# Dense chunks begun inside both entries, a top-2 search within layer 1's entry, and dense outputs ahead of unit scaling

**Trace summary.** How to read it: one execution, slowest core, us unless ns; L and a number is a source line. 1 busy time by engine, 2 the same in 40 slices (tenths; PEclk the granted TensorE clock), 3 DMA queues, 4 the chain that set the end, 5 groups by cost and what they waited for, 6 DMA issues and landing times.

```text
span 721.7 us, 12795 instructions
## 1 busy us (share of the span) xinstructions
PE 688.9 (95%) x3711; PEld 564.4 (78%) x3712; DVE 340.9 (47%) x898; ACT 167.9 (23%) x371; POOL 177.7 (25%) x235
## 2 busy tenths in 40 slices
PE   7989999799999999989989998997999999999997
PEld 6875788699999995656578855677999999997656
DVE  6784783364444444044467766203344444342063
ACT  1444222212222220211316642100111111111120
POOL 0760574050000004740003322770000000001770
PEclk9997999999999999999999989999999999999999
DMA  9999442542222214894020063221222222221361
GB/s 325 396 377 332 160 143 83 186 144 73 65 73 65 73 58 113 269 379 192 0 78 39 3 257 117 101 103 61 71 73 73 67 71 65 73 73 51 104 181 51
DMA packets 60573, 94.14 MB, mean 130 GB/s; under 512 B 9728, under 2 KB 51584, under 8 KB 57216
## 3 DMA queue, kind: packets, MB, share of 16 engines
q1 hardware_dynamic: 54400, 77.00, 30.9%
q0 software_dynamic: 6144, 16.79, 7.3%
HBM read 59.68 MB, written 34.08 MB: 130 GB/s over the span
## 4 chain that ended last, share of the span: by engine, by line
PE 82%; POOL 4%; DVE 4%; DMA 4%; issue 2%; SPq 2%; ACT 1%; DVEq 0%; ACTq 0%; POOLq 0%
PE ps L1424 20%; PE ps L1440 20%; PE ps L1470 11%; PE ps L1482 11%; PE ps L1352 6%; PE ps L1245 6%; POOL queue L619 4%; PE ps L1301 4%; SPq L532 2%; PE ps L1329 2%; PE ps L1280 2%; DMA units<-in_units 1%; DMA z_all<-queue 1%; PE ps L1251 1%; DMA units<-in_lora 1%
## 5 line engine op out<-in xcount | busy, mean ns | idle before, releaser
L1424 PEld LDWEIGHTS ps<-ring 128*128 128x128 f32 x1312 | 160.5, 193 | 7.4 <-issue 1.7
L1424 PE MATMUL ps<-ring 128*128 128x128 f32 x1312 | 161.5, 277 | 2.6 <-DVE ring L1117 2.6
L1440 PE MATMUL ps<-units,ring 128*128 x656 | 155.1, 380 | 0.5 <-issue 0.5
L1440 PEld LDWEIGHTS ps<-units,ring 128*128 128x128 f32 x656 | 118.3, 190 | 13.7 <-issue 1.0
L1470 PE MATMUL ps<-znt,units 128*128 (+1 forms) x256 | 117.7, 618 | 2.5 <-DVE units L1102 1.0
L1482 PE MATMUL ps<-units,ring 128*128 128x256 f32 x512 | 113.9, 383 | 5.2 <-DVE units L1180 2.9
L1482 PEld LDWEIGHTS ps<-units,ring 128*128 128x128 f32 x512 | 98.2, 192 | 23.1 <-issue 6.5
L644 POOL DMA_INDIRECT z_all<-answer,pos_i x32 | 31.1, 972 | 303.6 <-DMA answer<-ring 294.4
L1470 PEld LDWEIGHTS ps<-znt,units 128*128 128x128 f32 x256 | 50.4, 199 | 64.3 <-issue 63.2
L1117 DVE COPY ring<-units 128x1024 f32 x82 | 59.9, 731 | 48.4 <-issue 48.2
L619 POOL DMA_INDIRECT queue<-z_all,pos_i x64 | 64.6, 1010 | 65.0 <-DVE table L1007 46.1
(11 more groups left out here) (153 smaller groups left out, 637.6 us busy)
## 6 DMA issues: line engine op xcount, KB each, us to landing
units<-in_units SPq DMA_DIRECT2D x24, 1024.0 KB, 11.8
z_all<-queue SPq DMA_DIRECT2D x82, 128.0 KB, 2.0
answer<-ring SPq DMA_DIRECT2D x82, 128.0 KB, 1.7
queue<-units SPq DMA_DIRECT2D x1, 5760.0 KB, 24.1
queue<-ring SPq DMA_DIRECT2D x1, 4736.0 KB, 31.8
units<-in_x_cols SPq DMA_DIRECT2D x4, 512.0 KB, 9.3
res<-in_x_rows SPq DMA_DIRECT2D x4, 512.0 KB, 10.2
units<-in_w1c SPq DMA_DIRECT2D x4, 512.0 KB, 5.5
```

The costliest lines, as they stand in the source:

```text
L1424: i = mm(ps[2 + s][:, c * P:(c + 1) * P], q_w1[:, s, k * HID + c * P:k * HID + (c + 1) * P], q_col[:, s, k, :], start=(k == 0), stop=(k == ...
L1440: i = mm(ps[6 + s][:, 0:D], q_hidc[:, s, c, :], flat[:, bass.ds(at + W2_AT + c * D, D)], start=(c == 0), stop=(c == HC - 1))
```

**Starting point.**

| what | value |
|---|---|
| median of 3 runs | 725.27 us |
| profiled execution, its own time / span | 723.54 / 721.7 us |
| PE busy (share of the span) | 688.9 us (95%) |
| DVE / ACT / POOL busy | 340.9 / 167.9 / 177.7 us |
| granted TensorE clock, mean | 0.983 |
| granted clock in 54 to 72 us (slice 3 of 40) | 7 tenths |
| one hidden chunk (4 matmuls of 128x512) at full clock | 1.72 us |
| four output tiles (64 matmuls) undisturbed / in the first block behind layer 0's routed tiles | 13.8 / 18.9 us |
| layer 1: last logits ready to end of the top-2 search | 425.6 to 429.4 us |
| layer 1: scatter begins / first routed tile loaded | 445.06 / 490.3 us |

**Task.**

```python
x = x + L0_ffn(L0_cond(x, cond_8, ...))      # cond: one weight matrix per batch (base + mixed LoRA)
x = x + L1_ffn(L1_cond(x, cond_8, ...))      # cond: masked weights, mixed per batch

def L0_ffn(x):                               # 6 experts, hidden 512, top 2
    xn = layernorm(x)
    abel = gelu(xn @ aw1 + ab1) @ aw2 + ab2              # dense: 256 -> 1024 -> 256
    nonabel = moe(xn) @ expm(gens[0]) @ ... @ expm(gens[3])
    gate = sigmoid(concat(abel, nonabel) @ gc_w + gc_b)
    return x + abel * (1 - gate) + nonabel * gate

def L1_ffn(x):                               # 14 routed experts, 2 shared, hidden 512, top 2
    gates = softmax(x @ router_w)
    masked = top2(gates) / (sum of top2 + 1e-9)
    ffn = lambda w, W1, W2: silu(rmsnorm(x) * w @ W1) @ W2
    return sum_e masked[e] * ffn(e) + sum of the 2 shared ffn
```

**Modification.** Layer 0's entry computes hidden chunks 0 to 2 of dense block 0 in its steps 16 to 18, where it had filler matmuls; layer 1's entry computes chunk 0 in four quarters in its last four steps. Layer 1's top-2 search runs tile by tile within the entry. The rank products use PSUM banks 0 and 1, after chunk 7 in layer 0 and after chunk 2 in layer 1. VectorE adds the dense outputs of a block before it scales units, where it scaled them first; units 12 and 13 are loaded earlier. For the last four tiles the dense output is added last, and the row is stored right after it.

```diff
-        BOTH_STEP = 7
+        BOTH_STEP = 6
-        UNITS1_EARLY = (0, 1, 2, 3, 4, 5, 12, 13)
+        UNITS1_FIRST = (12, 13)
+        UNITS1_EARLY = (0, 1, 2, 3, 4, 5)
+        HID_BANKS = ((4, 2, 3, 5), (2, 3, 4, 5))
+        RANK_AT = (8, 3)
...
+            sp.wait_ge(L[0].o, TILES[0])
+            for s in UNITS1_FIRST:
+                sp.dma_start(units[:, s, :], units1[s]).then_inc(s_unit1[s], 16)
...
-                    sp.wait_ge(s_fin, (t + 1) * FINAL_STEPS)
+                    if t < NT - GROUP:
+                        sp.wait_ge(s_fin, (t + 1) * FINAL_STEPS)
+                    else:
+                        sp.wait_ge(L[1].doc, t + 2)
...
                             V.tensor_scalar(logits[:, t, 0:E], ps[6][:, 0:E], inv[:, t:t + 1], None, ALU.mult).then_inc(y.lgc, 1)
+                            if t >= 1:
+                                largest(l, t - 1)
+                            if t >= 2:
+                                which(l, t - 2)
...
                 for i in blocks:
-                    for u in scaled[i - blocks[0]]:
-                        scale_unit(u)
                     for t in range(4 * i, 4 * i + 4):
                         if l == 1:
                             add_dense(t)
...
+                    for u in scaled[i - blocks[0]]:
+                        scale_unit(u)
...
-            dense(0, range(DENSE_BEFORE[0], NBLK), [UNITS1_EARLY[0:2], UNITS1_EARLY[2:5], UNITS1_EARLY[5:8]])
+            dense(0, range(DENSE_BEFORE[0], NBLK), [UNITS1_FIRST, UNITS1_EARLY[0:2], UNITS1_EARLY[2:6]])
...
-            final(range(0, NT - GROUP))
+            for t in range(NT - GROUP):
+                final(t, True)
             for t in range(NT - GROUP, NT):
+                final(t, False)
+            for t in range(NT - GROUP, NT):
+                dve.wait_ge(s_fin, (t + 1) * FINAL_STEPS)
                 add_dense(t)
-                final([t])
...
+            def dense_chunk(l, i, c):
+
+                u = DENSE_SLOT[l] + c // HC
+                for k in range(KC):
+                    at = k * HID + (c % HC) * P
+                    m = mm(ps[HID_BANKS[l][c % 4]][:, :], units[:, u, at:at + P], znt[:, k, bass.ds(i * BLK, BLK)],
+                           start=(k == 0), stop=(k == KC - 1))
+                m.then_inc(L[l].dh, 1)
...
-                    elif l == 0:
+                    elif l == 0 and st.k < NT:
                         keep_awake(1)
...
+                    begun = st.k - NT - q
+                    if l == 0 and 0 <= begun < 3:
+                        dense_ready(l)
+                        dense_chunk(l, 0, begun)
+                    if l == 1 and 0 <= begun:
+                        dense_ready(l)
+                        dense_quarter(l, begun)
...
-                mm(ps[6][:, 0:n], upper, both, start=True, stop=True).then_inc(y.rank, 1)
-                mm(ps[7][:, 0:n], ones, both, start=True, stop=True).then_inc(y.rank, 1)
+                mm(ps[0][:, 0:n], upper, both, start=True, stop=True).then_inc(y.rank, 1)
+                mm(ps[1][:, 0:n], ones, both, start=True, stop=True).then_inc(y.rank, 1)
```

More of the change, by code:

```diff
@@ L386, in two_layers @@
             y.lgc = sem(f"logits_copied{l}")
+            y.top = sem(f"largest_logits{l}")
             y.route = sem(f"route_steps{l}")
@@ L427, in two_layers @@
         ENTRY_LAG = (0, 4)
-        ROUTE_STEPS = (32, 37)
+        ROUTE_STEPS = (31, 36)
+        WIDE = (8, 16)
         W1_LAG, HID_LAG, OUT_LAG, STORE_LAG = 1, 2, 3, 4
-        BOTH_STEP = 7
+        BOTH_STEP = 6
         SQUARE_AT = 6
@@ L535, in _ @@
                     ).then_inc(s_wst, 16)
-            sp.wait_ge(L[0].o, TILES[0])
             sp.wait_ge(L[0].oc, TILES[0])
@@ L566, in store @@
                     s, t = st.slot(0), st.tile(0)
-                    sp.wait_ge(s_fin, (t + 1) * FINAL_STEPS)
+                    if t < NT - GROUP:
+                        sp.wait_ge(s_fin, (t + 1) * FINAL_STEPS)
+                    else:
+                        sp.wait_ge(L[1].doc, t + 2)
                     sp.dma_start(out_v[bass.ds(t, 1), :, :].rearrange("a p d -> (a p) d"),
                                  res[:, bass.ds(t, 1), :].rearrange("p a d -> p (a d)")).then_inc(s_out[s], 16)
-            pipeline(sp, NT, 0, store)
+            unrolled(NT, 0, store)
             for s in range(2):
@@ L724, in route_exp @@
                 y = L[l]
-                act.wait_ge(y.route, 3)
+                act.wait_ge(y.route, 2)
                 e2 = scratch[l][:, 2, 0:NT]
@@ L735, in ranks @@
                 act.wait_ge(y.rank, 2)
-                for a, bank in ((4, 7), (5, 6)):
+                for a, bank in ((4, 1), (5, 0)):
                     n = NT * EXPERTS[l]
@@ L790, in one @@
                     for c in range(2 * HC):
-                        if between and c == 4:
+                        if between and c == RANK_AT[l]:
                             between(l)
@@ L796, in one @@
                         if l == 0:
-                            nc.scalar.activation(hid_col[:, c, :], ps[2 + c % 4][:, :], ACT.Gelu,
+                            nc.scalar.activation(hid_col[:, c, :], ps[HID_BANKS[l][c % 4]][:, :], ACT.Gelu,
                                                  bias=ab1[:, c:c + 1]).then_inc(y.da, 1)
                         else:
-                            nc.scalar.activation(hid_col[:, c, :], ps[2 + c % 4][:, :], ACT.Silu).then_inc(y.da, 1)
+                            nc.scalar.activation(hid_col[:, c, :], ps[HID_BANKS[l][c % 4]][:, :], ACT.Silu).then_inc(y.da, 1)
                         if l == 0 and not after_routed and c >= GENS:
                             scale(A_, 7, c - GENS)
+                    if between and RANK_AT[l] == 2 * HC:
+                        between(l)
                 if len(blocks) == 1:
@@ L915, in entry, with largest, which @@
                 unrolled(NT, q + 4, step)
+            def largest(l, t):
+                dve.wait_ge(L[l].lgc, t + 1)
+                return V.max(top[:, t, :], logits[:, t, 0:WIDE[l]]).then_inc(L[l].top, 1)
+            def which(l, t):
+                dve.wait_ge(L[l].top, t + 1)
+                return V.max_index(top_i[:, t, :], top[:, t, :], logits[:, t, 0:WIDE[l]])
             def route(l):
@@ L932, in route @@
                 e2, den, w_a, w_b = (scratch[l][:, 2, a * NT:(a + 1) * NT] for a in range(4))
[L933 to L939, removed]
+                for t in range((0, NT - 1)[l], NT):
+                    largest(l, t)
+                for t in range((0, NT - 2)[l], NT):
+                    i = which(l, t)
                 ch.then(i)
@@ L1002, in queues @@
                                         ends.unsqueeze(1).broadcast_to([P, NQ, E]), ALU.is_ge))
[L1003 to L1007, removed]
+                expert = scratch[l][:, 3, 64:64 + NQ]
+                ch.then(V.tensor_reduce(expert, at_or_before, AX.X, ALU.add))
+                ch.then(V.tensor_scalar(expert, expert, float(E - 1), None, ALU.min))
+                ch.then(V.tensor_scalar(table[:, 0, 0:NQ], expert, float(UNIT), float(EXPERT_SLOT[l] * UNIT), ALU.mult, ALU.add))
+                ch.then(V.tensor_scalar(table[:, 1, 0:NQ], expert, float(HC), None, ALU.mult))
                 assert ch.k == ROUTE_STEPS[l], ch.k
@@ L1202, in dense, with final @@
                                 mix(m)
-            def final(tiles):
+                    for u in scaled[i - blocks[0]]:
+                        scale_unit(u)
+            def final(t, added):
                 fin = Chain(dve, s_fin, FINAL_STEPS)
-                for t in tiles:
-                    fin.start(t)
-                    dve.wait_ge(L[1].gather[t // GROUP], 16 * TOPK * GROUP)
+                fin.start(t)
+                dve.wait_ge(L[1].gather[t // GROUP], 16 * TOPK * GROUP)
+                if added:
                     dve.wait_ge(L[1].doc, t + 2)
[L1211 to L1214, removed]
+                fin.then(V.scalar_tensor_tensor(res[:, t, :], z_all[:, t, :], gate_w8[:, 0, t:t + 1],
+                                                res[:, t, :], ALU.mult, ALU.add))
+                fin.did(V.scalar_tensor_tensor(res[:, t, :], second[:, t, :], gate_w8[:, 1, t:t + 1],
+                                               res[:, t, :], ALU.mult, ALU.add))
             prepare()
@@ L1268, in transpose2, with dense_ready, dense_quarter @@
                 i.then_inc(done, 1)
+            def dense_ready(l):
+                if l == 0:
+                    pe.wait_ge(s_dense0, 32)
+                else:
+                    pe.wait_ge(s_rms, 2 * KC * 2)
+                pe.wait_ge(L[l].ztc, GROUP)
+            def dense_chunk(l, i, c):
[5 more added lines that the diff above has]
+                m.then_inc(L[l].dh, 1)
+            def dense_quarter(l, part):
+                half, k = divmod(part, KC)
+                at = slice(half * BLK // 2, (half + 1) * BLK // 2)
```

(19 more changed lines are left out.)

**Estimate beforehand.** TensorE is busy 95% of the span, so only its idle and slow stretches can be won. Terms -1.7 + 1.4 + 5.0 + 1.0 = 5.7 us gained, so 719.5 us, range 714.5 to 723.

**After the run.** Run time went up by 0.59%.

The changed kernel takes 726.48 us (median of 15 runs, 725.45 to 730.62), the kernel before 724.14 us (15 runs, 716.92 to 726.30). The ratio is 1.0059, with a 95% interval of 1.0038 to 1.0081: slower by 0.6%, where 719.5 us was forecast.

A forecast was written before the change was run, and what follows sets the result against it.

The forecast's parts named there:

- Layer 0's hand-over: Entry 0 to dense work: TensorE stops after chunk 3, ranks come late, last dense addition 0.5 us later; 1.7 us lost.
- The clock: Layer 0's hand-over: if the 5 us stop lowers TensorE's clock, the last dense addition comes 2 to 3 us later.
- The forecast's own way to a slower kernel: Clock falls during chunks inside entry 0, route and late ranks slip 7 us, entry 1 starts cold; 728 us, slower 0.07.
- Its other half: Entry 1, in the case of about 728 us: it starts cold behind its scaling; no size of its own.
- The middle: Dense outputs no longer behind VectorE's wait for units, four units scaled ahead of entry 1; net 1.4 us gained.
- both terms: The middle: 64 matmuls fall from 18.9 to 13.8 us, 5.0 gained; four units scaled ahead of entry 1, 3.5 back.
- Layer 1's hand-over: Entry 1 to routed tiles: search nearly off the route, ranks after three chunks, scaling holds the routed start; 5.0 us gained.
- The end: Kernel's tail: two 0.48 us operations leave it; 1.0 us gained.

The follow-up runs named there:

- the three fastest: Ranks of layer 0 after chunk 3, some scaling moved, against the kernel before: 710.03 us; also with 8 fillers 710.77; instead with layer 0's search in its entry 709.23.

**Why the prediction was wrong.**

The main cause of the slower time: layer 0's rank products were put after hidden chunk 7, and everything that VectorE does for the queue positions, with the release of the dense outputs at its end, went late with them. With the ranks moved back to after chunk 3, and nothing else, the kernel took 714.64 us (0.9882 of before) instead of 726.48 (1.0059); with the ranks put after chunk 7 in the kernel before, and nothing else, that one took 732.64 us (1.0166). The kernel before was timed beside each run on the same chip, and its time differs from chip to chip, so the ratios are what compares.

**Layer 0's hand-over, forecast 1.7 us lost, measured 9.5.** Right was that TensorE would stop after chunk 3 (5.00 us) because the first gelu still waits for the route, and that the ranks would come late (77.23). The step that failed was the next: VectorE would go on with the ranks near 75 and reach its last dense addition only 0.5 us later than before, near 91.5. It went on at 79.09 and reached that addition at 101.58, 22.5 us later and not 16.5. The forecast's 16.5 us fit only if TensorE begins the dense outputs right behind the ranks. But the outputs wait for a count that VectorE gives out in its own list:

```python
queues(0, route(0))               # VectorE's list: queue positions, then
exponentials()                    # begins with dense_begun(0)
...
def dense_begun(l):
    dve.sem_inc(L[l].doc, 1)
...
pe.wait_ge(y.doc, 1 + 4 * i + max(j - 1, 0))     # TensorE, ahead of each output tile j
```

While the ranks came early this increment was there first, if by little: in the kernel before the last step of layer 0's queue positions ends at 76.74, and the outputs begin at 76.91 without a wait. In layer 1 the kernel before had the same order, and there the trace shows TensorE standing 2.20 us, until 0.16 us after the last step of the queue positions (the profile calls it `issue`, with no releaser):

```profile
70.01 7.06 PE L1470 MATMUL ps<-znt,units 128*128 128x512 f32 x16
76.91 14.05 PE L1482 MATMUL ps<-units,ring 128*128 128x256 f32 x64
...
444.58 0.19 DVE L1007 TENSOR_SCALAR table<-units 128x45 int32<-128x45 f32 x1
444.93 14.05 PE L1482 MATMUL ps<-units,ring 128*128 128x256 f32 x64 [2.20 <-issue]
```

With late ranks layer 0's increment came at 85.03 us, and TensorE stood 7.27 us. With the increment given out ahead of the queue positions, ranks still late, the kernel took 720.88 us (0.9995), the outputs began at 78.74, right behind the ranks, and VectorE needed 15.9 us from going on to its last addition, about what the forecast had counted. The Trainium skill (PSUM — Partial Sum Buffer, Engine vs sequencer instructions) says that VectorE's queue is strictly first in, first out; the trace agrees, an increment that works on no data waited through 5.9 us of steps that it has nothing to do with.

**The clock, priced at 2 to 3 us if a stop of 5 us lowers it, came twice.** Four chunks behind the stop of 5.00 us took 9.68 us instead of 7.06 (granted clock 0.51 from 66 to 73 us), and the 64 output matmuls behind the stop of 7.27 us took 16.46 instead of 14.05 (0.51 from 84 to 90 us). Matmuls without use put into the first stop brought the chunks to 7.13 us, so the stop does cost clock; but the late ranks still held the outputs for 7.27 us, and the kernel stayed at 725.51 us (1.006). The clock enlarged the loss and did not make it. The forecast's own way to a slower kernel, about 728 us, is not what happened, near as its time is: it had the clock fall while the chunks run inside entry 0, and there it was 1.00 (50 to 66 us). Its other half came true: entry 1 did start at a low clock behind its scaling.

**The middle, forecast 1.4 us won, measured 1.7, for another reason than given.** The wait in the first block's outputs went (from the last masked weights to entry 1 in 93.2 us instead of 98.1), and scaling ahead of entry 1 gave 3.2 back, so both terms (5.0 and 3.5, which make 1.5) were about right. But the forecast credited the 5.0 to the new order of outputs and scaling, and that the number agrees is luck. With the old order kept and only units 12 and 13 loaded and scaled first, the kernel before took 718.03 us (0.9946), with the 64 matmuls at 13.98 us; and the version with early ranks and the old order (710.97 us, 0.9853) was not slower than with the new one (714.64, 0.9882). With the earlier load there, the traces show the order only costing: 2.39 us of wait in entry 1 instead of 0.78, and a wait for scaling ahead of layer 1's routed tiles. The order without the earlier load was not run.

**Layer 1's hand-over, forecast 5.0 us won, measured 5.6.** From the last logits to the first routed tile in 60.5 us instead of 66.1, by an earlier search and ranks after three chunks: VectorE goes on with the ranks 6.1 us after the last logits (forecast 6.7, before 12.3). And, as forecast, the last four units scaled behind tile 7 hold the routed tiles (3.73 us of wait, the last scaling just ahead of it). The forecast did not name one thing that helped: the clock ahead of the ranks was 0.71 before (425 to 435 us) and 1.00 now (433 to 442). With this part undone alone, from the version with early ranks, the ratio goes from 0.9882 to 1.0024 (723.12 us), more than the 6.2 us that the traces show in this place.

**The end, forecast 1.0 us won, measured 0.8.** The last two operations left the tail. A part of the gain went back in the block's second pair of tiles, where TensorE waits 0.20 us for an addition that stands behind late gathered rows.

Left open: how much of the difference between any two versions is clock in untouched stages. The mean granted clock was 0.981 in the changed kernel's profiled execution and 0.993 with early ranks, more than layer 0's hand-over alone accounts for. The two changes in the tail were not run alone.

**What to carry to other kernels.**

When a producer moves later, follow every instruction behind it in its engine's list, bare semaphore increments too: a wait that the trace does not show today may only be one that is met early, here by less than 0.2 us, and the same order in another layer can show it. A product that another engine's long chain waits for (here 128x96, half a microsecond) goes as early as its inputs allow, ahead of bulk work that nobody waits for; the best place is a stop that is there anyway. And when a change has several parts, price the load order and the instruction order apart: here loading and scaling two units first won 5 us, and with that in place the new order of outputs and scaling won nothing that the runs can tell.

**What the runs showed of the hardware.**

Scaling on VectorE held the scatter on GpSimd: with sixteen scalings of 128x512 float32 in a row one scatter instruction took 4.05 us instead of 0.96 and ended 0.1 us after the last of them. With eight in a row, in the changed kernel, the two scatter instructions beside them took 1.22 and 1.20 us; with two at a time between dense additions (the version with early ranks that took 710.03 us) none took over 1.14. The Trainium skill (SBUF — State Buffer, Who interferes with whom) describes this: VectorE's two-port modes, which `tensor_scalar` can enter, lock GpSimd out of a shared port pair, and with it the writing of DMA descriptors. The trace agrees for that one instruction, though no row shows the mode that the scalings ran in; the next largest, 1.22 us in the same stretch, shows that not every instruction is held to the end.

The kernel before was timed over 715 to 729 us in these runs, with a granted clock of 0.992 down to 0.979. TensorE's clock fell behind each of the stops of 5.00 and 7.27 us, and did not fall where matmuls without use filled the first. The versions with early ranks and less scaling on the path had a higher mean clock (0.990 to 0.998 in the three fastest). That fewer stops also narrow the spread between executions is not shown: the three spread over 2 to 5 us, in four to six runs each.
